# Token layers in another order, and sixteen attention iterations written out in a row

## The chip, the cores and the metric

The kernel runs on one core of a Trainium2 chip. The metric is the device time of one execution in microseconds (us). The engines of the core work beside each other and each takes its own instructions in order: PE is the matrix engine (PEld is its weight load), DVE the vector engine, ACT the scalar engine, POOL the GpSimd engine, and SP issues most DMA transfers. Engines meet only through semaphores: an instruction counts one up when it is done, and another engine waits for a count.

## The reference

Four layers over 4 sequences of 1024 tokens with 128 channels, each with a residual sum and a layer norm behind it:

```python
x = layernorm(x + attention(x))        # 16 heads of 8 channels, causal, linear position bias
x = layernorm(x + ffn(x))
x = layernorm(x + (x + scan(x)))       # the scan layer returns x + out itself
x = layernorm(x + experts(x))

def ffn(x):                            # ternary weights w, a scale s for each output
    h = silu((x @ w1) * s1) * ((x @ w2) * s2)      # 128 -> 512
    h = gelu((h @ h1) * sh1)                       # 512 -> 512, the first inner layer
    h = gelu((h @ h2) * sh2)                       # 512 -> 512, the second inner layer
    return (h @ w3) * s3                           # 512 -> 128

def scan(x):
    gate = sigmoid(x @ W_in[:128] + b);  val = x @ W_in[128:] + b
    b_t = gate * tanh(val @ W_s + b_s)
    h_t = (1 - gate_t) * h_(t-1) + b_t             # along 1024 tokens
    return h @ W_o + b_o

def experts(x):                        # one expert of 8 by argmax, and a shared one
    return geglu_shared(x) + geglu_e(x)[e = argmax(x @ Wg)]
```

## The kernel before, in words

The program has four stages, one after the other: `project` makes queries, keys and values; `attend` (L443) is the attention; `token_layers` (L931) does the output projection, the feed-forward layer, the scan layer, the shared expert and the sorting of tokens to experts; `experts` runs the eight experts over the sorted tokens.

**Attention.** It has 16 iterations (`ITERS`), one for each sequence and quad of four heads. `iterations` (L474) runs them: iteration 0 is written out, then a hardware loop (`Fori`) makes three passes over a body of four iterations, then iterations 13, 14 and 15 are written out. In a written-out iteration the number `i` is known when the program is built and every wait has a constant; in the loop it is a register. Every engine has its own copy of this order, so each engine has its own loop and its own return at the end of a pass. An iteration has twelve steps. In each step PE makes scores (L630), ACT takes the exponential (L713), POOL masks the diagonal tiles (L588), PE multiplies by the values (L647); between these PE makes score rows for the maximum of a later iteration (L609, L615) that DVE reduces (L735), and once in an iteration PE turns these maxima (L622). POOL begins each iteration with a copy of the values (`v_quad`, L578).

**Token layers.** 4096 tokens are 8 groups of 512. The work on a group is cut into tasks, and the list `TOKEN_STEP` (L830) is one step of a pipeline: `(stage, piece, lag)` says that in step u the task belongs to group u + lag. So a step holds the feed-forward layer of one group (lag 0), the first part of the next (lag 1), the scan layer of the one before (lag -1), and the shared expert and the sorting of the one before that (lag -2). All engines walk the same list in the same order, and each does its part of a task. Two steps make a body; two bodies are written out, a loop makes two passes of the body, and two more are written out (`bodies`, L886).

The stages that the change and the prediction speak of:

- `gate0` (4 pieces): PE makes a pair of products, ACT the silu, DVE the product of both. `split0`: ACT rounds the result to `hid_a`, POOL subtracts to get the rest (L1067).
- `hid1` (4 pieces, the first inner layer): PE makes 8 matmuls, ACT applies gelu twice (L1241), to an unrounded copy and to `hid_b`; POOL subtracts (L1070) to get the rest.
- `hid2` (4 pieces, the second inner layer): 8 matmuls for a quarter of the outputs, four on the rounded parts of `hid_b` and four on the rests (`hidden`, L1113). The first quarter waits for each part as it comes.
- `down`: 32 matmuls from hid2 to tokens. `norm_down`, pieces 0 to 6: on DVE the residual sum, statistics, a reciprocal root by three rounds of three small instructions (L242 to L244), and the scaling to `x2` (L247). `norm_mix` and `norm_scan` are the same for the attention output (`x1`) and the scan layer (`x3`).
- `turn1`, `turn2`, `turn3`: PE turns x1, x2, x3; ACT copies, DVE subtracts (L1331).
- `scan_in`: a pair of products, then on DVE a sum and two scalings (L1335 to L1338). `scan_mid`: two matmuls, a tanh, then on DVE a product (L1342) and the scan along the tokens (L1346). `scan_out`: 8 matmuls on the scanned state.
- `gate_s` (4 pieces), `down_s`: the shared expert; DVE's product goes to `hid_b_whole` (L1324). `route`, `rank`, `scatter`: the choice of the expert, the place of each token (DVE, L1353 to L1373), and POOL's four indirect DMAs that write the group out (L1057).

PSUM results stand in banks of four kinds (`BANK_OF`): one "turn" bank, one "tok" bank, two "pair" banks, two "hid" banks. A task that writes a bank waits until the earlier user of that bank has been read.

What the prediction's steps touch: `iterations` L474 to L481; `TOKEN_STEP` L830 to L841; `hidden` and `task` of PE L1113 to L1182; `rank` on DVE L1361 to L1373.

## Time and profile before

| what | value |
|---|---|
| median of 3 runs | 1101.4 us (1098.07 to 1102.59) |
| the profiled execution's own time | 1096.99 us |
| its span, first to last instruction | 1095.2 us |
| projection, then start of attention | to about 68 us |
| attention | to about 510 us |
| token layers | about 513 to 924 us |
| experts, to the end | about 937 to 1095 us |
| mean granted clock of PE | 0.932 |

How to read it: the span is that of one profiled execution, 1.8 us shorter than its own time; the stages follow one another, so what a stage saves comes off the time. Times in the rows below are us from the span's start.

### The profile page before, as it was taken

The numbers are of one execution on the slowest core, as the hardware profiler recorded it, in microseconds if no ns is written. First come the engines' busy times: TensorE is split into PE (matmuls) and PEld (weight loads), VectorE is DVE, ScalarE is ACT, GpSimd is POOL, SyncE is SP. The second block draws the span as 40 slices with busy tenths as digits, with TensorE's granted clock in tenths as the row PEclk, the third lists the DMA queues.
The fourth block names the chain that finished last, engine by engine and source line by source line (L and its number), as shares of the span: only waits on it lengthen the run. The fifth ranks groups of instructions, "written<-read, shape, count | busy, mean of one in ns | idle before, by whom it ended". The sixth has DMA issues, their size and how long they took to land. (4 is left out here: it accounts for less than half of the span.)

```text
span 1095.2 us, 23286 instructions
## 1 busy us (share of the span) xinstructions
PE 930.1 (85%) x6922; PEld 571.8 (52%) x6923; DVE 828.2 (76%) x2174; ACT 557.0 (51%) x861; POOL 315.3 (29%) x446
## 2 busy tenths in 40 slices
PE   6699999899998999986679998989988856589993
PEld 4333333334333333322457777777777645468882
DVE  5898999879997999968456788777787564267674
ACT  4306767667666767785443453534534411344441
POOL 5402222222222222242231324234232321232224
PEclk9658999989999999998798999999999986699997
DMA  4620111101110100034300000010000001312210
GB/s 161 222 78 15 32 32 33 35 30 32 32 33 32 32 32 32 2 117 159 109 1 10 24 7 31 1 29 29 1 21 1 20 20 49 135 43 66 62 44 29
DMA packets 30872, 51.20 MB, mean 47 GB/s; under 512 B 7576, under 2 KB 20376, under 8 KB 30384
## 3 DMA queue, kind: packets, MB, share of 16 engines
q1 hardware_dynamic: 27952, 43.04, 12.3%
q0 software_dynamic: 2816, 6.84, 1.7%
q8 instruction: 58, 0.95, 0.4%
q14 instruction: 46, 0.38, 0.1%
HBM read 34.36 MB, written 15.23 MB: 45 GB/s over the span
## 5 line engine op out<-in xcount | busy, mean ns | idle before, releaser
L713 ACT ACTIVATE probs<-ps_score 128x1024 f32<-128x1024 f32 (+3 forms) x384 | 290.6, 813 | 166.7 <-PE ps_score L630 165.4
L735 DVE TENSOR_REDUCE row_max<-ps_ring 128x1 f32<-128x512 f32 (+2 forms) x448 | 264.9, 644 | 33.5 <-PE ps_ring L609 22.2
L609 PE MATMUL ps_ring<-k_rows,q_rows 62*128 62x512 bf16 (+3 forms) x768 | 215.3, 353 | 21.6 <-DVE row_max L735 8.4
L588 POOL TENSOR_SCALAR_AFFINE_SELECT probs<-probs 128x256 f32<-128x256 f32 x256 | 106.2, 421 | 347.9 <-ACT probs L713 345.3
L647 PE MATMUL ps_out<-probs,v_quad 128*16 128x512 f32 (+3 forms) x1536 | 162.4, 495 | 1.2 <-ACT out_rows L702 0.7
L609 PEld LDWEIGHTS ps_ring<-k_rows,q_rows 62*128 62x128 bf16 x768 | 65.3, 95 | 186.3 <-DVE row_max L735 110.0
L630 PE MATMUL ps_score<-q_rows,k_rows 64*128 64x512 bf16 (+3 forms) x768 | 149.5, 335 | 15.3 <-issue 7.2
L735 DVE TENSOR_REDUCE row_max_late<-ps_ring 128x2 f32<-128x256 f32 (+2 forms) x192 | 103.6, 593 | 4.9 <-PE ps_ring L615 3.3
L1104 PE MATMUL ps_pair<-x_t,upper_parts 128*128 128x512 f32 x288 | 95.9, 423 | 11.0 <-DVE hid_b_whole L1324 6.9
L615 PE MATMUL ps_ring<-mask 64*128 64x64 bf16 x1024 | 97.7, 197 | 0.0
L615 PEld LDWEIGHTS ps_ring<-mask 64*128 64x128 bf16 x1024 | 83.9, 100 | 24.1 <-issue 6.9
L1067 POOL TENSOR_TENSOR hid_a<-gated,hid_a 128x512 fp32r<-128x512 f32 x32 | 40.4, 1282 | 140.2 <-ACT hid_a L1218 140.2
L1104 PE MATMUL ps_hid<-hid_b,upper_parts 128*128 128x512 f32 x256 | 67.8, 403 | 9.2 <-ACT hid_b L1241 5.7
L630 PEld LDWEIGHTS ps_score<-q_rows,k_rows 64*128 64x128 bf16 x768 | 50.4, 94 | 45.9 <-ACT probs L713 25.4
L1104 PE MATMUL ps_hid<-hid_a,upper_parts 128*128 128x512 f32 x256 | 70.8, 417 | 2.1 <-POOL hid_a L1067 1.5
L1104 PEld LDWEIGHTS ps_pair<-x_t,upper_parts 128*128 128x128 f32 x288 | 54.6, 197 | 30.0 <-DVE hid_b_whole L1324 9.8
L1070 POOL TENSOR_TENSOR hid_b<-unsplit,hid_b 128x512 fp32r<-128x512 f32 x32 | 43.3, 1355 | 67.1 <-ACT hid_b L1241 67.0
L1512 POOL DMA_INDIRECT out<-expert_normal,expert_out_ids x40 | 38.4, 961 | 78.9 <-DVE expert_normal L247 69.8
L1104 PEld LDWEIGHTS ps_hid<-hid_b,upper_parts 128*128 128x128 f32 x256 | 46.3, 188 | 24.5 <-ACT hid_b L1241 9.1
L1104 PEld LDWEIGHTS ps_hid<-hid_a,upper_parts 128*128 128x128 f32 x256 | 48.3, 193 | 17.5 <-issue 3.4
L1057 POOL DMA_INDIRECT slots<-group_slots,slot_at x32 | 31.4, 981 | 86.8 <-DVEq L1387 61.1
L1604 ACT ACTIVATE expert_hid_t<-expert_ps_h 128x512 f32<-128x512 f32 x40 | 23.9, 598 | 63.7 <-PE expert_ps_h L1546 63.7
(184 smaller groups left out, 1534.0 us busy)
## 6 DMA issues: line engine op xcount, KB each, us to landing
qk_parts<-probs SPq DMA_DIRECT2D x8, 768.0 KB, 5.7
expert_rows<-slots SPq DMA_DIRECT2D x40, 128.5 KB, 2.1
sb_e<-in_e SPq DMA_DIRECT2D x2, 2048.0 KB, 10.8
q_rows<-qk_parts SPq DMA_DIRECT2D x32, 96.0 KB
k_rows<-qk_parts SPq DMA_DIRECT2D x32, 96.0 KB
q_rows<-qk_parts SPq DMA_DIRECT2D x32, 64.0 KB
k_rows<-qk_parts SPq DMA_DIRECT2D x32, 64.0 KB
x_g<-in_x SPq DMA_DIRECT2D x8, 256.0 KB, 3.3
```

The costliest lines, as they stand in the source:

```text
L588: pool.affine_select(out=tile, in_=tile, compare_op=ALU.is_ge, fill=0.0, base=0, pattern=[[0, 2], [1, P]], channel_multiplier=-1).then_inc ...
L609: last = pe.matmul(out, q_rows[u][row(a, 0, MAX_ROWS), pair, qb * P:(qb + 1) * P], k_rows[u][row(a, 0, MAX_ROWS), pair, k0:k0 + nk], start ...
L615: last = pe.matmul(out[:, at:at + HALF], mask[row(a, 0, HALF), h, :], mask[row(a, 0, HALF), 2, 0:HALF], start=False, stop=h == 1)
L630: last = pe.matmul(ps_score[:, 2 * pair + a, span(s):GROUP], k_rows[u][row(a, 0, ROWS), pair, kb * P:(kb + 1) * P], q_rows[u][row(a, 0, RO ...
L647: last = pe.matmul(ps_out[32 * j:32 * j + VCOLS, span(s):GROUP], v_quad[u % 2][:, kb, j * VCOLS:(j + 1) * VCOLS], probs[:, s % (LAG + 1), ...
L713: act.activation(probs[:, s % (LAG + 1), 2 * pair:2 * pair + 2, span(s):GROUP], ps_score[:, 2 * pair:2 * pair + 2, span(s):GROUP], ACT.Exp ...
L735: dve.tensor_reduce(out, ps_ring[:, place[1], 0:len(heads) * nk].rearrange("p (m k) -> p m k", k=nk), axis=AX.X, op=ALU.max).then_inc(ring ...
L1057: pool.indirect_dma_start(n.slots[:, :], bass.IndirectOffsetOnAxis(slot_at[:, k:k + 1], 0), slots[:, k, :], None).then_inc(scattered, 16)
L1067: pool.tensor_tensor(hid_a[:, 1, m, :], gated[:, m % 2, :], hid_a[:, 0, m, :].bitcast(F32), ALU.subtract).then_inc(gated_split, 1)
L1070: pool.tensor_tensor(hid_b[:, 1, m, :], unsplit[:, m % 2, :], hid_b[:, 0, m, :].bitcast(F32), ALU.subtract).then_inc(hid_split, 1)
L1104: last = pe.matmul(out, (upper, lower)[weight][k][at], x[part], start=start and i == 0, stop=stop and i == len(parts) - 1)
L1512: pool.indirect_dma_start(n.out[:, :], bass.IndirectOffsetOnAxis(out_ids[:, k:k + 1], 0), normal[:, k, :], None).then_inc(scattered, 16)
```

## The change

In the attention the hardware loop goes: all iterations from 1 to 15 are written out. In the token layers the list of tasks is in another order: `down` of a group stands in the next step, behind the first piece of that group's successor in `gate0`; the pieces of `norm_down` come later between the shared expert's pieces and end before `rank`, where they ended behind it; the pieces of `norm_mix` all come before `scan_mid`, which moves behind the last piece of `hid1`; the pieces 0 and 1 of `hid2` stand together. PE makes these two quarters in one function, `hidden_two`: three rounded parts for each quarter, then the fourth for each, then the rests in the same way. On DVE `rank` gives its PSUM bank free after the last instruction that reads it, two instructions earlier. No instruction of computation is added or taken away.

```diff
--- before.py
+++ after.py
@@ -474,10 +474,7 @@
         def iterations(eng, body):
 
             body(0, 0)
-            with eng.Fori(0, ITERS // AHEAD - 1) as k:
-                for u in range(AHEAD):
-                    body(AHEAD * k + 1 + u, (1 + u) % AHEAD)
-            for i in range(ITERS - AHEAD + 1, ITERS):
+            for i in range(1, ITERS):
                 body(i, i % AHEAD)
 
         def known(i, value):
@@ -828,16 +825,16 @@
 
 
 TOKEN_STEP = (
-    ("norm_down", 0, -1), ("gate0", 0, 0), ("turn3", 0, -2), ("gate0", 1, 0), ("split0", 0, 0), ("norm_down", 1, -1),
-    ("split0", 1, 0), ("gate0", 2, 0), ("gate0", 3, 0), ("route", 0, -2), ("gate_s", 0, -2), ("norm_down", 2, -1),
-    ("split0", 2, 0), ("split0", 3, 0), ("gate_s", 1, -2), ("norm_down", 3, -1), ("attn", 0, 1), ("norm_down", 4, -1),
-    ("gate_s", 2, -2), ("gate_s", 3, -2), ("hid1", 0, 0), ("rank", 0, -2), ("norm_down", 5, -1), ("norm_down", 6, -1),
-    ("scatter", 0, -2), ("down_s", 0, -2), ("turn2", 0, -1), ("mix", 0, 1), ("norm_mix", 0, 1), ("norm_mix", 1, 1),
-    ("norm_mix", 2, 1), ("hid1", 1, 0), ("scan_in", 0, -1), ("hid1", 2, 0), ("scan_mid", 0, -1), ("norm_mix", 3, 1),
-    ("norm_mix", 4, 1), ("norm_mix", 5, 1), ("norm_mix", 6, 1), ("hid1", 3, 0), ("take", 0, 2), ("hid2", 0, 0),
-    ("scan_out", 0, -1), ("norm_scan", 0, -1), ("norm_scan", 1, -1), ("norm_scan", 2, -1), ("hid2", 1, 0),
+    ("gate0", 0, 0), ("down", 0, -1), ("norm_down", 0, -1), ("turn3", 0, -2), ("gate0", 1, 0), ("split0", 0, 0),
+    ("norm_down", 1, -1), ("split0", 1, 0), ("gate0", 2, 0), ("gate0", 3, 0), ("route", 0, -2), ("gate_s", 0, -2),
+    ("split0", 2, 0), ("split0", 3, 0), ("gate_s", 1, -2), ("norm_down", 2, -1), ("attn", 0, 1), ("gate_s", 2, -2),
+    ("norm_down", 3, -1), ("gate_s", 3, -2), ("hid1", 0, 0), ("norm_down", 4, -1), ("norm_down", 5, -1), ("norm_down", 6, -1),
+    ("rank", 0, -2), ("scatter", 0, -2), ("down_s", 0, -2), ("turn2", 0, -1), ("mix", 0, 1), ("norm_mix", 0, 1),
+    ("norm_mix", 1, 1), ("norm_mix", 2, 1), ("hid1", 1, 0), ("scan_in", 0, -1), ("hid1", 2, 0), ("norm_mix", 3, 1),
+    ("norm_mix", 4, 1), ("norm_mix", 5, 1), ("norm_mix", 6, 1), ("hid1", 3, 0), ("take", 0, 2), ("scan_mid", 0, -1),
+    ("hid2", 0, 0), ("hid2", 1, 0), ("scan_out", 0, -1), ("norm_scan", 0, -1), ("norm_scan", 1, -1), ("norm_scan", 2, -1),
     ("turn1", 0, 1), ("norm_scan", 3, -1), ("norm_scan", 4, -1), ("norm_scan", 5, -1), ("norm_scan", 6, -1),
-    ("hid2", 2, 0), ("hid2", 3, 0), ("down", 0, 0),
+    ("hid2", 2, 0), ("hid2", 3, 0),
 )
 
 BANK_OF = {"attn": "turn", "turn1": "turn", "turn2": "turn", "turn3": "turn",
@@ -1120,8 +1117,24 @@
                                         parts, part == 0 and i == 0, part == 1 and i == HT - 1)
                 last.then_inc(hid_made, 1)
 
+            def hidden_two(b, r, k, src, ready):
+
+                places = [(0, 0, range(HT - 1)), (1, 0, range(HT - 1)), (0, 0, (HT - 1,)), (1, 0, (HT - 1,)),
+                          (0, 1, range(HT - 1)), (1, 1, range(HT - 1)), (0, 1, (HT - 1,)), (1, 1, (HT - 1,))]
+                for m, part, tiles in places:
+                    if m == 1 and part == 0 and tiles[0] == 0:
+                        wait(pe, hid_free, before(b, r, "hid2", 1) - BANKS["hid"] + 1)
+                    for i in tiles:
+                        if m == 0:
+                            ready(part, i)
+                        last = products(ps_hid[:, bank(r, "hid2", m), :], k, (slice(None), i, slice(m * P, (m + 1) * P)),
+                                        (src[:, 0, i, :], src[:, 1, i, :]), (upper_of(k), LOWER)[part],
+                                        part == 0 and i == 0, part == 1 and i == HT - 1)
+                    if part == 1 and tiles[-1] == HT - 1:
+                        last.then_inc(hid_made, 1)
+
             def task(b, r, stage, m):
-                if stage not in BANK_OF:
+                if stage not in BANK_OF or (stage, m) == ("hid2", 1):
                     return
                 t, g, kind = 2 * b + r, r % 2, BANK_OF[stage]
                 q, part = bank(r, stage, m), slice(m * P, (m + 1) * P)
@@ -1156,8 +1169,12 @@
                 elif stage == "hid1":
                     hidden(m, q, "h1_t", hid_a, lambda part, i: pe.wait_ge((gated_upper, gated_split)[part], HT * t + i + 1))
                 elif stage == "hid2":
-                    hidden(m, q, "h2_t", hid_b, lambda part, i: pe.wait_ge(hid_split, HT * t + i + 1) if part else
-                           pe.wait_ge(hid_free, before(b, r, "hid1", i) + 1))
+                    ready = lambda part, i: (pe.wait_ge(hid_split, HT * t + i + 1) if part else
+                                             pe.wait_ge(hid_free, before(b, r, "hid1", i) + 1))
+                    if m == 0:
+                        hidden_two(b, r, "h2_t", hid_b, ready)
+                    else:
+                        hidden(m, q, "h2_t", hid_b, ready)
                 elif stage == "down":
                     pe.wait_ge(hid_free, before(b, r, "hid2", HT - 1) + 1)
                     if known(b) and t == 0:
@@ -1366,10 +1383,10 @@
                         link(dve.tensor_tensor(ends[g][:, k, :], last, all_of[:, k, :], ALU.add))
 
                     link(dve.tensor_tensor(where[:, :, :], ends[g][:, :, :], all_of, ALU.subtract))
-                    link(dve.tensor_tensor(where[:, :, :], where[:, :, :], ranks, ALU.add))
+                    dve.tensor_tensor(where[:, :, :], where[:, :, :], ranks, ALU.add).then_inc(turn_free, 1)
+                    dve.wait_ge(turn_free, use + 1)
                     link(dve.tensor_tensor(where[:, :, :], where[:, :, :], chosen[:, :, :], ALU.mult))
-                    dve.tensor_reduce(slot_sum[:, :], where[:, :, :], axis=AX.X, op=ALU.add).then_inc(turn_free, 1)
-                    dve.wait_ge(turn_free, use + 1)
+                    link(dve.tensor_reduce(slot_sum[:, :], where[:, :, :], axis=AX.X, op=ALU.add))
                     dve.tensor_copy(slot_at[:, :], slot_sum[:, :]).then_inc(placed, 1)
                     if known(b) and t == GROUPS - 1:
 
```

## Rows read from the trace of the kernel before

**Rows 1.** The page, part 1: busy us, share of the span, instructions.

```profile
PE 930.1 (85%) x6922; PEld 571.8 (52%) x6923; DVE 828.2 (76%) x2174; ACT 557.0 (51%) x861; POOL 315.3 (29%) x446
```

**Rows 2.** Timeline of PE in attention: start us, us, what [idle before, releaser].

```profile
220.51 0.61 PE L630 MATMUL ps_score<-q_rows,k_rows 64*128 64x512 bf16 x2 [3.71 <-issue]
...
331.01 0.39 PE L630 MATMUL ps_score<-q_rows,k_rows 64*128 64x512 bf16 x2 [3.50 <-issue]
```

**Rows 3.** Timeline of PE in attention, line 622, once in an iteration.

```profile
202.32 0.28 PE L622 MATMUL ps_ring<-eye,row_max 128*32 128x128 f32 x1
...
233.92 0.29 PE L622 MATMUL ps_ring<-eye,row_max 128*32 128x128 f32 x1
...
313.02 0.28 PE L622 MATMUL ps_ring<-eye,row_max 128*32 128x128 f32 x1
...
343.33 0.28 PE L622 MATMUL ps_ring<-eye,row_max 128*32 128x128 f32 x1
```

**Rows 4.** Timeline of POOL in attention, line 578, first of an iteration.

```profile
410.18 0.61 POOL L578 COPY v_quad<-values 128x512 f32 x1
...
436.54 0.61 POOL L578 COPY v_quad<-values 128x512 f32<-128x512 f32 x1
...
463.34 0.61 POOL L578 COPY v_quad<-values 128x512 f32<-128x512 f32 x1
```

**Rows 5.** Windows: us, PE, PEld, DVE, ACT, POOL busy (instructions), PEclk, DMA, GB/s.

```profile
689.61:734.97 45.36, 41.20 (x228) 33.36 (x228) 36.16 (x114) 20.53 (x34) 14.89 (x13) 1.00 0.07 18
```

**Rows 6.** Timeline of PE over one group's step of the token layers.

```profile
705.75 0.50 PE L1104 MATMUL ps_pair<-x_t,upper_parts 128*128 128x512 f32 x1 [1.15 <-DVE hid_b_whole L1324]
...
714.21 0.63 PE L1083 MATMUL ps_turn<-sb_eye,x 128*128 128x128 f32 x4 [0.94 <-DVE x L247]
...
717.63 0.40 PE L1104 MATMUL ps_pair<-x_t,upper_parts 128*128 128x512 f32 x1
...
723.56 0.84 PE L1104 MATMUL ps_hid<-hid_b,upper_parts 128*128 128x512 f32 x3
725.15 1.19 PE L1104 MATMUL ps_hid<-hid_b,upper_parts 128*128 128x512 f32 x4 [0.76 <-ACT hid_b L1241]
...
726.78 0.50 PE L1104 MATMUL ps_hid<-hid_b,upper_parts 128*128 128x512 f32 x1 [0.43 <-POOL hid_b L1070]
727.12 1.05 PE L1090 MATMUL ps_tok<-sb_wo_t,state 128*128 128x128 f32 x8
...
730.29 3.90 PE L1104 MATMUL ps_hid<-hid_b,upper_parts 128*128 128x512 f32 x16
734.97 3.84 PE L1090 MATMUL ps_tok<-sb_w_t,hid_whole 128*128 128x128 f32 x32 [0.78 <-ACT hid_whole L1246]
```

**Rows 7.** Timeline of DVE in the second half of that step.

```profile
722.03 0.41 DVE L1338 TENSOR_SCALAR activ<-activ 128x512 f32<-128x512 f32 x1
723.03 1.30 DVE L1342 TENSOR_TENSOR val<-activ 128x512 f32<-128x512 f32 x1 [0.59 <-ACT activ L1253]
724.37 1.28 DVE L1346 TENSOR_TENSOR_SCAN state<-kept,state,val 128x512 f32<-128x512 f32 x1
725.57 1.18 DVE L242 TENSOR_TENSOR rs<-rs 128x4 f32<-128x4 f32 x1
...
727.53 0.16 DVE L242 TENSOR_TENSOR rs<-rs 128x4 f32<-128x4 f32 x1
...
728.71 1.12 DVE L247 TENSOR_SCALAR x<-summed_x,moments,rs 128x128 f32<-128x128 f32 x4
729.95 0.69 DVE L1298 TENSOR_TENSOR summed_x<-ps_tok,sb_b_o 128x512 f32<-128x512 f32 x1
...
733.52 0.69 DVE L1331 TENSOR_TENSOR x_t<-ps_turn,x_t 128x512 fp32r<-128x512 f32 x1
```

**Rows 8.** Timeline of POOL in the same stretch.

```profile
725.18 1.55 POOL L1070 TENSOR_TENSOR hid_b<-unsplit,hid_b 128x512 fp32r<-128x512 f32 x1 [1.40 <-ACT hid_b L1241]
```

**Rows 9.** Groups by line: busy us, mean ns, idle us before them.

```profile
L1209 ACT ACT_TABLE_LOAD x16 | 20.5, 1283 | 0.3
```

## The prediction, made before the result was known

> **What bounds the kernel now.** I read the page's busy table first: PE is busy 85% of the span, DVE 76%, the others about half or less [rows 1]. With the matrix engine that full, a change pays only where PE stands idle, so I went on to the stages and asked in each what PE waits for. In attention the timeline of PE shows two long stops that name no other engine [rows 2], and an instruction that comes once in an iteration shows what they cost [rows 3]. In the token layers one group's step takes 45.36 us, of which PE works 41.20 at the full granted clock [rows 5]; the timeline shows five waits in it [rows 6], and the same five come back in the steps around it. So the chain there runs through PE with short detours over DVE, ACT and POOL, and what a reordering is worth is read from those five and from the waits that it makes anew.
>
> **Attention.** A steady iteration takes 436.54 - 410.18 = 26.36 us [rows 4]. The iterations that hold the two stops take 233.92 - 202.32 = 31.60 and 343.33 - 313.02 = 30.31 [rows 3]. These stops stand where a pass of the loop ends and the next begins; PE is idle 3.71 and 3.50 us [rows 2], and the first matmuls behind the first stop are slower too (0.61 against 0.39 for the same pair). Nothing else differs: the three iterations between two stops begin with the same transfers and have no stop. Written out, there is no return, so 5.24 + 3.95 = 9.2 us go.
>
> Against this stands the one steady iteration that is written out already, the thirteenth: 463.34 - 436.54 = 26.80 us, 0.44 more than in the loop [rows 4]. Part of that is leaving the loop, paid once; how much, no row tells. Twelve iterations change to this form. Bounds are 0 and 0.44 each; I take 0.30, nearer to the row, so 3.6 us come back. Attention gains 9.2 - 3.6 = 5.6 us, between 3.9 and 9.2.
>
> The Trainium skill (Runtime: NRT & Kernel Launch, section Instruction fetch mechanics) says that instructions are fetched ahead in order at a cost mostly hidden, and that a taken branch out of the part held makes the engine wait for a fetch. The two stops agree with its second half; by its first half a written-out iteration costs nothing, and the sum below would be 3.6 us lower. The 0.44 us of the thirteenth iteration is a row against that.
>
> **Token layers, what goes.** Sixteen matmuls in a row take 3.90 us and one takes 0.40, so they start (3.90 - 0.40)/15 = 0.233 apart [rows 6]. A matmul thus overlaps the next by 0.17, and an idle time that a row counts from its end delays the next start by 0.17 more.
>
> - The wait of 1.15 for `hid_b_whole`: the last shared-expert quarter needs the bank of the second, whose product stands on DVE behind the statistics of `norm_down`. The change puts that product first. 1.32 each, in six steps: 7.9.
> - The wait of 0.94 for x2 before `turn2`: `norm_down` now ends before `rank` begins. 1.11 each, in six steps: 6.7. (The first group's, several times as long, is not in the sum.)
> - The first quarter of `hid2` takes 727.12 - 723.56 = 3.56 us against 8 x 0.233 = 1.86: 1.70 lost to the two waits for hid_b. The fourth part came 725.15 - 723.56 = 1.59 after the quarter began. Now `scan_mid` lies between: from 717.63 to 723.56 there are 5.93 us with 22 matmuls of 0.233, so it has 0.80. With three parts of the first quarter that makes 1.50, and the second quarter's bank comes free with the same instruction, so at most 0.1 stays. The last rest came after 3.22 us; it is now wanted at 0.80 + 14 x 0.233 = 4.06. All eight groups: 13.6.
> - The wait of 0.78 before `down`: four matmuls of the next `gate0`, 0.93, now stand in front. 0.95 each, in seven groups (the last has no successor): 6.6. The silu of that piece now meets a table load of 1.28 [rows 9]; its result is wanted only behind `down`'s 3.84, which hides it. Without that cover it would cost about 1 us a step.
>
> Together 34.9 us. The moves carry no DMA of their own; POOL's four indirect DMAs stay between the first and second subtraction of `hid1`.
>
> **What comes in their place.** In the trace DVE did the product and the scan of `scan_mid` before the second half of `norm_mix`; now that half comes first. From the end of `scan_in`'s last scaling, 722.03 + 0.41 = 722.44, the string is 725.57 to 729.83 = 4.26 (`norm_mix`), then 1.30 and 1.28 [rows 7]: the state is there at 729.28. PE needs 5.93 for the four tasks from `scan_in`, as before, and 16 x 0.233 = 3.73 for the two quarters, so it wants `scan_out` at 717.63 + 9.66 = 727.29. A new wait of 2.0 us, in the six steps that hold all three tasks: 12.0. Queued behind it on PE are `turn1` and the rest of hid2, and DVE's `norm_scan` waits with it. From below: one of the small instructions took 1.18 where its like takes 0.16, until POOL's subtraction ended at 726.73 [rows 7, 8], and the product may have been held too; without such holds the wait is 0. From above: 3.5, if another subtraction of 1.55 falls whole into the string.
>
> The Trainium skill (SBUF — State Buffer, section Who interferes with whom) says that DVE and POOL share a pair of ports under an exclusive lock: of two such instructions the later one stands still until the earlier ends. The trace agrees: the held instruction ended at 726.75, 0.02 behind POOL's. By that rule every subtraction that moves beside the string counts whole, and the wait lies at its upper end; that is the second rival.
>
> `gate0` now follows hid2 at once and waits for `turn1`. DVE has 729.95 to 733.52 + 0.69, so 4.26, and can begin when `scan_out` ends, 1.05 after it starts: 5.31. PE arrives after 730.29 - 727.12 - 1.86 = 1.31 for `scan_out` and `turn1`, and 3.73: 5.04. A wait of 0.3, in six steps: 1.8 (0 to 6). `mix` waits for DVE's sum behind `rank`, which now has `norm_down` in front: I take 0.4 of the 0.94 that `turn2` lost, from 0 to 0.9; six steps: 2.4. The earlier release of the bank in `rank` then gates nothing and counts as 0; without it `turn2` could keep its 1.11.
>
> Net: 34.9 - 12.0 - 1.8 - 2.4 = 18.7 us. With attention 24.3. Against the profiled execution's own 1096.99 that is 1072.7; this execution is 4.4 us below the median of the runs shown, so against the median, 1101.4 - 24.3 = 1077 us.
>
> **Rivals.** First, DVE's string is not held and no wait at `scan_out` forms: for it, DVE is busy 36.16 of 45.36 us [rows 5] and has room; against it, POOL's subtractions follow the same `hid1` pieces as before. 12 us better: 1065. Second, the holds reach their upper end: 6 x 3.5 = 21 at `scan_out`, 9 worse: 1086. Third, the stops in attention are not the loop's return but a refetch of something else and stay: 1101.4 - 18.7 = 1083, or 1086 if the iterations also get longer; against it, there are two returns and two stops. Fourth, on the other side: the indirect DMAs, which come behind `rank`, start so late that all later subtractions slip, and the string at `scan_out` is held by each in turn while ACT waits for POOL before it can overwrite the unrounded copy. The kernel is slower than before by half a per cent once this wait reaches 2.0 + (24.3 + 5.5)/6 = 7.0 us a step; at 8 it is 1077 + 36 = 1113. For it speaks that POOL holds DVE at all; against it, that `rank` now starts less than 2 us later at most and POOL is busy only 14.89 of 45.36.
>
> **Chances.** Forecast 0.53, first rival 0.20, second 0.15, third 0.08, fourth 0.04. With every unknown at its better end the time is 1101.4 - 34.9 - 9.2 = 1057, at its worse end about that of before. For 8 in 10 I give 1063 to 1091. About half a per cent, 5.5 us, is what a measurement can tell here. Faster by more: 0.91, from all cases but the fourth and the tails of the second and third; within it 0.05; slower 0.04.
>
> **What would show it.** Right: no idle of over 2 us on PE in the iterations, their length 26.4 to 26.8; steps of about 43 us; no wait before the last shared-expert quarter, within hid2's first half or before `down`; a wait for the state before `scan_out` of 1 to 3.5 us, and short ones before `gate0` and `mix`. Wrong: iterations over 27.1, which give the 9.2 us back; steps of 45 us or more; subtractions of POOL late enough that hid2 waits for them.

## The result: 1088.1 us, less than half of the forecast gain, and the profile after

The changed kernel takes 1088.13 us (median of 6 runs, 1085.67 to 1091.88), the kernel before beside it 1099.65. The ratio is 0.9907, with a 95% interval of 0.9886 to 0.9929: 10 us faster, between 8 and 12.5. The forecast was 24. The profiled execution took 1086.95 us, its span is 1085.2.

The page's busy table of the changed kernel (line numbers in attention are 3 lower than before, and so are most of PE's and POOL's in the token layers; those of DVE and ACT there are 17 higher):

```profile
PE 930.1 (86%) x6922; PEld 577.8 (53%) x6923; DVE 823.7 (76%) x2174; ACT 554.3 (51%) x861; POOL 313.2 (29%) x446
```

PE's busy time is that of [rows 1] to the tenth, so in sum the gain is idle time. The stretches in which matmuls run slower, at a lower granted clock, are others than before, as shown below. In attention the timelines of PE and of POOL at the places of [rows 3] and [rows 4] read (start us, us):

```profile
202.94 0.27 PE L619 MATMUL ps_ring<-eye,row_max 128*32 128x128 f32 x1
...
229.39 0.27 PE L619 MATMUL ps_ring<-eye,row_max 128*32 128x128 f32 x1
```

```profile
402.25 0.61 POOL L575 COPY v_quad<-values 128x512 f32<-128x512 f32 x1
...
428.70 0.61 POOL L575 COPY v_quad<-values 128x512 f32<-128x512 f32 x1
...
455.42 0.61 POOL L575 COPY v_quad<-values 128x512 f32<-128x512 f32 x1
```

The iteration that held a stop takes 229.39 - 202.94 = 26.45 us where it took 31.60; the steady one 428.70 - 402.25 = 26.45 where it took 26.36; the thirteenth 455.42 - 428.70 = 26.72. The last turning of the maxima comes 474.91 - 466.99 = 7.9 us earlier, but the token layers begin only 513.79 - 507.31 = 6.5 us earlier. PE's first turn there, before and after:

```profile
513.79 1.11 PE L1083 MATMUL ps_turn<-sb_eye,attn 128*128 128x128 f32 x4 [3.28 <-DVEq L1387]
```

```profile
507.31 1.11 PE L1080 MATMUL ps_turn<-sb_eye,attn 128*128 128x128 f32 x4 [3.38 <-DVEq L1404]
```

In the changed kernel's last iteration the granted clock is 0.50 from 483.36 to 486.77; the kernel before has no such stretch there. From the first turn of the token layers to the last product into the token bank there were 923.41 - 513.79 = 409.6 us; now 914.00 - 507.31 = 406.7. So 2.9 us came from the token layers, where 18.7 were forecast.

Two neighbouring steps of the changed kernel, from one `down` to the next (windows, columns as in [rows 5]):

```profile
729.04:773.57 44.53, 40.61 (x229) 33.78 (x229) 34.85 (x111) 20.98 (x34) 14.72 (x13) 1.00 0.05 18
773.57:818.30 44.73, 41.91 (x229) 35.02 (x228) 35.42 (x116) 19.93 (x34) 14.19 (x12) 0.96 0.04 13
```

They are 44.5 and 44.7 us long instead of 45.36, not 43. The three steps before them take 46.0, 45.5 and 47.0, so the five together take 227.8 us where the kernel before has 226.3: the 2.9 us come from the first and the last groups, and the steady steps gained nothing. In the second of the two shown PE is busy 1.3 us longer with the same 229 matmuls, and the granted clock is below 1. The timeline of PE in it:

```profile
779.88 1.20 PE L1101 MATMUL ps_pair<-x_t,upper_parts 128*128 128x512 f32 x4 [0.30 <-DVE gated L1339]
...
794.67 0.66 PE L1080 MATMUL ps_turn<-sb_eye,x 128*128 128x128 f32 x4
795.98 1.16 PE L1087 MATMUL ps_tok<-sb_wo_t,attn_t 128*128 128x128 f32 x8 [0.65 <-DVE group_slots L1399]
...
804.36 4.33 PE L1101 MATMUL ps_hid<-hid_b,upper_parts 128*128 128x512 f32 x16
810.56 1.61 PE L1087 MATMUL ps_tok<-sb_wo_t,state 128*128 128x128 f32 x8 [1.87 <-DVE state L1363]
811.97 1.06 PE L1080 MATMUL ps_turn<-sb_eye,x 128*128 128x128 f32 x4
812.68 4.75 PE L1101 MATMUL ps_hid<-hid_b,upper_parts 128*128 128x512 f32 x16
817.27 1.10 PE L1101 MATMUL ps_pair<-x_t,upper_parts 128*128 128x512 f32 x4
```

The five waits of [rows 6] are gone from their places in this step (0.24 to 0.27 before `turn2` is left in three others). One wait of 1.87 us before `scan_out` (L1087 on the state) is new, and 0.65 before `mix`. Behind the new wait the matmuls are slower: turning x1 takes 1.06 where the step before has 0.60, the 16 of hid2 take 4.75 where it has 3.90. The same three lines in the step before, with as long a wait:

```profile
767.00 1.13 PE L1087 MATMUL ps_tok<-sb_wo_t,state 128*128 128x128 f32 x8 [2.16 <-DVE state L1363]
767.96 0.60 PE L1080 MATMUL ps_turn<-sb_eye,x 128*128 128x128 f32 x4
768.32 3.90 PE L1101 MATMUL ps_hid<-hid_b,upper_parts 128*128 128x512 f32 x16
```

Windows ahead of, in and behind the wait say why:

```profile
808.70:810.56 1.86, 0.00 (x0) 0.03 (x1) 1.68 (x2) 1.07 (x2) 0.00 (x0) 1.00 0.00 0
811.04:814.45 3.41, 3.41 (x14) 3.11 (x14) 2.10 (x6) 0.60 (x1) 0.00 (x0) 0.50 0.00 0
814.45:818.00 3.55, 3.55 (x17) 2.82 (x15) 2.86 (x18) 1.22 (x2) 0.00 (x0) 1.00 0.01 2
```

PE stood still from 808.70 to 810.56, and from 811.04 to 814.45 the granted clock is 0.50 (1.2 GHz); below, a stretch like this is called a low stretch. From scan_out's start to gate0's there are 817.27 - 810.56 = 6.71 us; in the step before, at the full clock, 767.00 to the end of hid2's 16 at 768.32 + 16 x 0.233 = 772.05 make 5.05. The stretch costs 1.66 us. There are six in the token layers that the kernel before has not: four of the six waits for the state have one behind them, one more stands behind a wait of 0.78 within gate0, and one in the last group.

### The profile page after: what moved, and what is told of

It reads as the page before. It is cut to its first block and busy times, and to the rows that moved or that the text cites. A ratio compares the mean times of both kernels' runs of the same rounds, so it can differ in the third digit from the quotient of the medians.

```text
span 1085.2 us, 21264 instructions
## 1 busy us (share of the span) xinstructions
PE 930.1 (86%) x6922; PEld 577.8 (53%) x6923; DVE 823.7 (76%) x2174; ACT 554.3 (51%) x861; POOL 313.2 (29%) x446
## 3 DMA queue, kind: packets, MB, share of 16 engines
q0 software_dynamic: 2816, 6.84, 1.8%
## 5 line engine op out<-in xcount | busy, mean ns | idle before, releaser
L606 PE MATMUL ps_ring<-k_rows,q_rows 62*128 62x512 bf16 (+3 forms) x768 | 211.9, 349 | 24.8 <-DVE row_max L732 10.5
L627 PE MATMUL ps_score<-q_rows,k_rows 64*128 64x512 bf16 (+3 forms) x768 | 146.4, 331 | 9.0 <-ACT probs L710 8.4
L1101 PE MATMUL ps_hid<-hid_b,upper_parts 128*128 128x512 f32 x256 | 70.2, 427 | 1.3 <-ACT hid_b L1258 1.2
L1101 PEld LDWEIGHTS ps_pair<-x_t,upper_parts 128*128 128x128 f32 x288 | 57.4, 205 | 22.8 <-DVE gated L1339 5.9
L1101 PE MATMUL ps_hid<-hid_a,upper_parts 128*128 128x512 f32 x256 | 66.2, 403 | 2.2 <-POOL hid_a L1064 1.5
L1246 ACT ACTIVATE x_t<-ps_turn 128x512 fp32r<-128x512 f32 x24 | 14.3, 598 | 94.9 <-PE ps_turn L1080 94.9
L1101 PEld LDWEIGHTS ps_hid<-hid_b,upper_parts 128*128 128x128 f32 x256 | 50.1, 201 | 17.3 <-ACT hid_b L1258 3.7
```

The lines of the kernel that those rows point to most:

```text
L606: last = pe.matmul(out, q_rows[u][row(a, 0, MAX_ROWS), pair, qb * P:(qb + 1) * P], k_rows[u][row(a, 0, MAX_ROWS), pair, k0:k0 + nk], start ...
L627: last = pe.matmul(ps_score[:, 2 * pair + a, span(s):GROUP], k_rows[u][row(a, 0, ROWS), pair, kb * P:(kb + 1) * P], q_rows[u][row(a, 0, RO ...
L1101: last = pe.matmul(out, (upper, lower)[weight][k][at], x[part], start=start and i == 0, stop=stop and i == len(parts) - 1)
```

## Experiments

Every kernel was timed in five rounds beside the kernel before. "x us less" below is 1 minus the ratio, times 1099.

### The parts alone

Attention loop put back in the changed kernel:

```diff
-            for i in range(1, ITERS):
+            with eng.Fori(0, ITERS // AHEAD - 1) as k:
+                for u in range(AHEAD):
+                    body(AHEAD * k + 1 + u, (1 + u) % AHEAD)
+            for i in range(ITERS - AHEAD + 1, ITERS):
                 body(i, i % AHEAD)
```

> The changed kernel with the attention loop put back (three passes over four iterations, as before); the token layers stay in the new order. Theory A, the two stops stood at the loop's returns and written-out iterations cost little: the stops come back, and the time is 7 to 8 us above the changed kernel's 1088.1, about 1096 (ratio to before about 0.997), because the last turning of maxima in attention came 474.91 - 466.99 = 7.9 us earlier in the changed kernel. The new order of the token layers alone is then worth only some 3 us. Rival, the stops have another cause than the return or the gain in attention is one of chance: 1088, and no stop at the returns.

Measured: 1094.55 us, ratio 0.9957 (0.9940 to 0.9973), 4.7 us less than before. The attention's part is 10.2 - 4.7 = 5.5 us, the token layers' 4.7; by the two intervals, each is known to about 2 or 3 us. The stop is back on PE's timeline:

```profile
219.76 0.61 PE L630 MATMUL ps_score<-q_rows,k_rows 64*128 64x512 bf16 x2 [3.77 <-issue]
```

Its token layers are those of the changed kernel and have the same five long waits for the state, 1.87 to 2.46 us; only two of them have a low stretch behind them. Two others stand behind waits of 0.39 and 0.31 within gate0.

The pieces of `norm_down` alone, in the kernel before (with the earlier release of rank's bank):

```diff
-    ... ("norm_down", 2, -1), ("split0", 2, 0), ("split0", 3, 0), ("gate_s", 1, -2), ("norm_down", 3, -1), ("attn", 0, 1),
-    ("norm_down", 4, -1), ("gate_s", 2, -2), ("gate_s", 3, -2), ("hid1", 0, 0), ("rank", 0, -2), ("norm_down", 5, -1), ("norm_down", 6, -1),
+    ... ("split0", 2, 0), ("split0", 3, 0), ("gate_s", 1, -2), ("norm_down", 2, -1), ("attn", 0, 1), ("gate_s", 2, -2), ("norm_down", 3, -1),
+    ("gate_s", 3, -2), ("hid1", 0, 0), ("norm_down", 4, -1), ("norm_down", 5, -1), ("norm_down", 6, -1), ("rank", 0, -2),
```

> The kernel before with one edit: the pieces of norm_down stand as in the changed kernel (after the shared expert's second and third piece and after hid1's first, all ahead of rank), and rank gives its bank free two instructions earlier. By the prediction's steps for it: 1.32 and 1.11 in each of six steps go and 0.4 comes for mix, 12 less than before's 1097.4 to 1099.5: about 1086. Rival: of the two waits 1.36 a step stays, as in the changed kernel (0.75 before mix and 0.27 before turn2, each with 0.17): 6 x 1.07 = 6 less, about 1092. Second rival, as in the run with two quarters together: the waits are one lateness of DVE, seen at several places, and what is gained early in the step is lost again before hid2: 1097.

Measured: 1090.48, ratio 0.9937 (0.9919 to 0.9955), 6.9 us less. The first rival holds: 0.24 to 0.28 before `turn2` and 0.65 to 0.79 before `mix` are left, and the steps take 44.1 us.

`down` alone, in the kernel before:

```diff
-    ("norm_down", 0, -1), ("gate0", 0, 0), ("turn3", 0, -2), ...
-    ("hid2", 2, 0), ("hid2", 3, 0), ("down", 0, 0),
+    ("gate0", 0, 0), ("down", 0, -1), ("norm_down", 0, -1), ("turn3", 0, -2), ...
+    ("hid2", 2, 0), ("hid2", 3, 0),
```

> The kernel before with one edit: down, with the first piece of norm_down behind it, stands behind the first piece of the next gate0. By the prediction's step for it, 0.95 us in each of seven groups, 6.6 less than before's 1099.5: about 1093. Rival: the first piece of gate0 then has to wait for turn1, or DVE's product for a silu behind the table load, and the statistics of norm_down come a microsecond later, so that turn2 waits a microsecond longer: the gain is given back, 1098 to 1100.

Measured: 1093.58, ratio 0.9970 (0.9959 to 0.9981), 3.3 us less: half of the step's 6.6. `down` no longer waits; the wait before the last piece of gate0, for the product of the second, grows from 0.14 to 0.38, and to 0.78 in one step.

Two quarters together alone, in the old order:

```diff
-    ("hid2", 0, 0), ("scan_out", 0, -1), ("norm_scan", 0, -1), ("norm_scan", 1, -1), ("norm_scan", 2, -1), ("hid2", 1, 0),
+    ("hid2", 0, 0), ("hid2", 1, 0), ("scan_out", 0, -1), ("norm_scan", 0, -1), ("norm_scan", 1, -1), ("norm_scan", 2, -1),
```

> The kernel before with one edit that counts: the first two quarters of hid2 are made together in the new function, and scan_out follows them (rank also gives its bank free two instructions earlier); scan_mid and everything else stay in the old order, the attention loop too. By the prediction's step for it, 1.70 us in each of eight groups less some 0.3 for the fourth part, which now has less cover: 11 less, about 1088. Rival, the wait only moves on: the same string of DVE sets turn1 (x1 from norm_mix) and the state, and PE, which arrives earlier, waits there instead: 3 to 5 less, 1095.

Measured: 1096.83, ratio 0.9996 (0.9982 to 1.0010): nothing, and less even than the rival said. Its timeline of PE:

```profile
768.86 3.26 PE L1104 MATMUL ps_hid<-hid_b,upper_parts 128*128 128x512 f32 x13 [0.75 <-ACT hid_b L1261]
771.95 1.06 PE L1090 MATMUL ps_tok<-sb_wo_t,state 128*128 128x128 f32 x8
773.53 0.66 PE L1083 MATMUL ps_turn<-sb_eye,x 128*128 128x128 f32 x4 [0.52 <-DVE x L247]
```

The wait for the rest has moved to `turn1`, which waits for x1, the end of DVE's string (L247); the steps are 45.34 to 45.39 us, as before.

### The wait before scan_out

`scan_mid` back at its old place, all else as changed:

```diff
-    ("hid1", 2, 0), ("norm_mix", 3, 1), ... ("hid1", 3, 0), ("take", 0, 2), ("scan_mid", 0, -1),
+    ("hid1", 2, 0), ("scan_mid", 0, -1), ("norm_mix", 3, 1), ... ("hid1", 3, 0), ("take", 0, 2),
```

> The changed kernel with scan_mid alone moved back to its old place, behind the third piece of hid1 and ahead of the second half of norm_mix. Theory C, the wait of 1.9 to 2.7 us before scan_out is what eats the gain, twice: by its length, and by the granted clock, which stands at 0.50 for 3.4 us behind it in five of the six steps (16 matmuls of hid2 then take 4.4 to 5.1 us in place of 3.9): the product and the scan come about 4.2 us earlier, the wait goes, no low stretch in the steady steps; hid2's first half waits some 0.2 us for the fourth part of hid_b. 6 x (2.3 + 1.6 - 0.2) = 22 us less, about 1066. Theory W, only the length counts and the low stretch costs nothing: 6 x 2.1 = 13 less, 1075. Rival D, DVE has no slack and the second half of norm_mix is then late for turn1: 1082 to 1088, with a new wait before turn1 or gate0.

Measured: 1077.62, ratio 0.9814 (0.9792 to 0.9835), 20.4 us less. So the move of `scan_mid` costs 10.2 us in the changed kernel. The expectation of 1066 was wrong by half: the wait for the state is gone, but others stand in its place, as its rival D said, and two low stretches stay, behind waits of 0.38 and 0.79 within gate0 (PE's timeline):

```profile
756.41 3.29 PE L1101 MATMUL ps_hid<-hid_b,upper_parts 128*128 128x512 f32 x13 [0.75 <-ACT hid_b L1258]
759.54 1.06 PE L1087 MATMUL ps_tok<-sb_wo_t,state 128*128 128x128 f32 x8
761.06 0.66 PE L1080 MATMUL ps_turn<-sb_eye,x 128*128 128x128 f32 x4 [0.47 <-DVE x L247]
```

Six matmuls to fill the wait:

```diff
+                    for i in range(6):
+                        pe.matmul(ps_tok[:, :], upper["h2_t"][:, i % HT, 0:P], hid_b[:, 0, i % HT, :], start=True, stop=True)
                     pe.wait_ge(state_made, t + 1)
```

> The changed kernel with six more matmuls (128x512, about 1.4 us) on PE between the wait for the bank and the wait for the state, ahead of scan_out; their result is overwritten by scan_out. PE then stands idle about 0.5 to 1.3 us there instead of 1.9 to 2.7, and the state comes when it came. Theory C, the granted clock falls because PE stood idle so long: the low stretches behind scan_out go, 5 x 1.6 = 8 us less, minus about 2 us in the two steps where nothing had to be waited for: 1082, although PE has 48 matmuls more to do. Theory W, the low stretch costs nothing, as something else sets the pace: 1088 to 1090. Rival, the clock falls for another reason: low stretches stay, 1088 to 1090.

Measured: 1082.63, ratio 0.9847 (0.9827 to 0.9868): 16.8 us less than before, 6.6 less than without the extra matmuls. Timeline of PE and, in the second fence, a window behind the wait:

```profile
672.52 1.52 PE L1188 MATMUL ps_tok<-hid_b,upper_parts 128*128 128x512 f32 x6
674.79 1.16 PE L1087 MATMUL ps_tok<-sb_wo_t,state 128*128 128x128 f32 x8 [0.75 <-DVE state L1365]
675.79 0.60 PE L1080 MATMUL ps_turn<-sb_eye,x 128*128 128x128 f32 x4
676.14 3.92 PE L1101 MATMUL ps_hid<-hid_b,upper_parts 128*128 128x512 f32 x16
```

```profile
674.83:678.50 3.67, 3.67 (x22) 3.27 (x23) 2.29 (x7) 0.82 (x2) 0.00 (x0) 1.00 0.00 0
```

In its step the state comes only 0.1 to 0.5 us earlier, PE has 48 matmuls more to do, and the kernel is faster: the clock stays at 1.00 (2.4 GHz) through all steady steps. It is not the one trace alone: the mean granted clock is 0.934 to 0.936 in all five executions, and 0.918 to 0.928 in the six of the changed kernel. Step by step, 44.8, 44.3, 45.4, 44.4 and 43.8 us stand against 46.0, 45.5, 47.0, 44.5 and 44.7; the one that gains nearly nothing (0.2) is the one that had no low stretch.

`turn1` ahead of `scan_out`, and in a second kernel hid2's third quarter too:

```diff
-    ("hid2", 1, 0), ("scan_out", 0, -1), ("norm_scan", 0, -1), ... ("turn1", 0, 1), ...
+    ("hid2", 1, 0), ("turn1", 0, 1), ("scan_out", 0, -1), ("norm_scan", 0, -1), ...
```

> The changed kernel with turn1 (the turning of x1, which is ready by then) ahead of scan_out, so that its 0.7 us on PE fall into the wait for the state. Theory C (a wait of over 1.9 us costs its length and a stretch at half the granted clock behind it): the wait shrinks to about 1.3 us, the short wait of gate0 for turn1 (0.35 in two steps) goes, and fewer low stretches follow: 6 x 0.8 + 5 x 1.4 = 12 less than 1088, about 1076. Theory W (only lengths count): 6 x 0.8 = 5 less, 1083. Rival: turn1's copy and subtraction now stand on ACT and DVE ahead of the scan layer's sum and delay it: 1088 or more.

Measured: 1080.43, ratio 0.9850 (0.9833 to 0.9867). The wait is 1.29 to 1.36 in the five steps, none with a low stretch behind it: 6.3 us less than the changed kernel, nearer to W's 5 than to C's 12. What C says of the clock is seen behind these waits, but not its price: `turn1`, earlier now, waits 0.22 to 0.61 for x1 itself, and low stretches are left within gate0 (behind a wait of 0.3) and in the last group.

> The changed kernel with turn1 and the third quarter of hid2 (8 matmuls, 1.9 us) ahead of scan_out. PE has 2.6 us of work of its own while the state is made, and the state is awaited for 1.9 to 2.7. Theory C: no wait for the state, no low stretch behind it: 6 x (2.3 + 0.2) + 5 x 1.5 = 22 less, about 1066. Rival: the bank of the third quarter, free only when ACT has read the first, takes the wait over (0.5 to 1 us), and norm_scan, 0.5 us later, makes turn3 of the next step late: 1076 to 1080.

Measured: 1076.42, ratio 0.9819 (0.9802 to 0.9836). No wait for the state is left (PE's timeline):

```profile
758.33 0.66 PE L1080 MATMUL ps_turn<-sb_eye,x 128*128 128x128 f32 x4 [0.22 <-DVE x L247]
758.74 2.08 PE L1101 MATMUL ps_hid<-hid_b,upper_parts 128*128 128x512 f32 x8
760.65 1.06 PE L1087 MATMUL ps_tok<-sb_wo_t,state 128*128 128x128 f32 x8
```

It is 9.7 us less than the changed kernel where 22 were expected. Steady steps take 42.1 to 43.5 us, but the one that holds the token loop's return takes 48.96: some 6.5 of the missing 12 us are there (below). Where the rest is stays open.

### Why the state is late

DVE in the changed kernel, and POOL beside it (timelines):

```profile
791.45 2.06 DVE L247 TENSOR_SCALAR x<-summed_x,moments,rs 128x128 f32<-128x128 f32 x4
...
803.76 1.17 DVE L243 TENSOR_TENSOR rs<-rs 128x4 f32<-128x4 f32 x1
...
805.56 1.20 DVE L244 SCALAR_TENSOR_TENSOR rs<-rs 128x4 f32<-128x4 f32 x1
...
808.41 0.68 DVE L1359 TENSOR_TENSOR val<-activ 128x512 f32<-128x512 f32 x1
809.13 1.28 DVE L1363 TENSOR_TENSOR_SCAN state<-kept,state,val 128x512 f32<-128x512 f32 x1
```

```profile
792.07 1.36 POOL L1067 TENSOR_TENSOR hid_b<-unsplit,hid_b 128x512 fp32r<-128x512 f32 x1 [4.72 <-ACT hid_b L1258]
...
803.63 1.28 POOL L1067 TENSOR_TENSOR hid_b<-unsplit,hid_b 128x512 fp32r<-128x512 f32 x1 [0.73 <-ACT hid_b L1258]
805.44 1.30 POOL L1067 TENSOR_TENSOR hid_b<-unsplit,hid_b 128x512 fp32r<-128x512 f32 x1 [0.54 <-ACT hid_b L1258]
```

Two instructions that take 0.16 us elsewhere take 1.17 and 1.20; they end at 804.93 and 806.76, POOL's subtractions at 804.91 and 806.74. The scaling to x2 (four instructions, 1.12 elsewhere) takes 2.06 beside a third, and ends at 793.51, 0.08 behind it. To test it, POOL's subtraction was cut; the rest for the second inner layer is left out for 504 of 512 columns:

```diff
+            pool.memset(hid_b[:, 1, :, :].bitcast(F32), 0.0)
...
-                    pool.tensor_tensor(hid_b[:, 1, m, :], unsplit[:, m % 2, :], hid_b[:, 0, m, :].bitcast(F32), ALU.subtract)
+                    pool.tensor_tensor(hid_b[:, 1, m, 0:8], unsplit[:, m % 2, 0:8], hid_b[:, 0, m, 0:8].bitcast(F32), ALU.subtract)
```

> The changed kernel with POOL's subtraction after each hid1 piece cut to 8 of 512 columns, so that the rest for the second inner layer is left out for the other columns (they hold zeros). Theory H, DVE's string before scan_out is late because two of its small instructions stand still until a subtraction of POOL ends (1.17 and 1.20 us for 0.16), and the scaling before rank likewise (2.06 for 1.12): all three shrink, the wait before scan_out goes from 2.3 to about 0.3 us, the wait of mix (0.7) goes, no low stretch follows: 6 x (2.0 + 0.7 + 1.5) = 25 us less, about 1063. Rival, the string is long in itself and not held: no instruction of DVE changes, about 1088.

Measured: 1062.82, ratio 0.9681 (0.9661 to 0.9701). DVE's same lines, and PE's scan_out:

```profile
742.83 0.16 DVE L243 TENSOR_TENSOR rs<-rs 128x4 f32<-128x4 f32 x1
...
743.62 0.16 DVE L244 SCALAR_TENSOR_TENSOR rs<-rs 128x4 f32<-128x4 f32 x1
...
747.05 1.22 DVE L1364 TENSOR_TENSOR_SCAN state<-kept,val 128x512 f32<-128x512 f32 x1
```

```profile
748.75 1.06 PE L1088 MATMUL ps_tok<-sb_wo_t,state 128*128 128x128 f32 x8
```

No hold, no wait for the state, steps of 41.1 to 42.7 us. The same cut in the kernel before:

> The kernel before with POOL's subtraction after each hid1 piece cut to 8 of 512 columns (the rest for the second inner layer is left out for the other columns). With the same cut the changed kernel takes 1062.8. Theory H, the new order would have brought what was forecast (18.7 us in the token layers, about 7 in the attention) if POOL did not hold DVE in the moved string: the old order gains little by the cut, 3 to 5 us, as its waits come from the order of DVE's work: about 1093, and the new order is 30 us better under the cut. Rival, holds cost both orders alike: the old order gains 20 to 25 too, about 1075, and the new order is worth some 12 under the cut as without it.

Measured: 1088.84, ratio 0.9915 (0.9892 to 0.9938): 9.3 us less than before, more than 3 to 5, far from 20. Under the cut the whole change is worth 35.1 - 9.3 = 25.8 us, of which 5.5 are attention: the new order brings 20 us where POOL does not hold DVE. The forecast had 18.7 with a hold of 2.0 us a step in it and, by its first rival, 30.7 without, so the cut does not give all of it back.

### The return of the token loop

In the step with the return DVE's first product for gate0 stands behind an idle time that names no engine (timeline of DVE, changed kernel):

```profile
686.17 0.75 DVE L1339 SCALAR_TENSOR_TENSOR gated<-ps_pair,sb_s,activ 128x512 f32<-128x512 f32 x1 [2.46 <-issue]
```

The edit, in the changed kernel and in the kernel before (and the same for the loop over `links`):

```diff
-            with eng.Fori(1, GROUPS // 2 - 1) as b:
+            for b in range(1, GROUPS // 2 - 1):
                 body(b)
```

> The changed kernel with one edit: the loop over the bodies of the token layers (two passes of two steps) is written out too. Theory L: in the new order the first task behind the loop's return is gate0, whose product on DVE PE needs at once; the step with the return took 47.02 us against 45.5 for those around it, with a wait of 0.78 for that product in place of 0.38 and a second stretch at half the granted clock. Written out, that step is like the others: 1.5 to 3 us less than 1088, about 1086. By the run with and without this loop in the further reordered kernel, 1076.2 against 1067.6, it could be up to 8. Rival: the return costs nothing here, 1088.

Measured: 1085.71, ratio 0.9871 (0.9852 to 0.9891), 4 us less than the changed kernel; the two intervals overlap, so the size is rough. The step falls from 47.0 to 45.1 us, its wait from 0.78 to 0.31. Of its five long waits for the state (1.87 to 2.43 us) three have a low stretch behind them, and two low stretches stand behind waits of 0.3 within gate0.

> The kernel before with the same edit. In the old order the step with the return took 45.36 us as the others, as norm_down's sum stands first in the list and nobody waits for it soon. Theory L: no difference, 1098 to 1100. Rival: written-out steps are cheaper in themselves: 1095 or less.

Measured: 1098.23, ratio 0.9998 (0.9986 to 1.0009). The old order pays nothing for the return.

### A better version

From the kernel with hid2's quarter ahead of scan_out, two more moves, and the loop written out:

```diff
-    ("turn3", 0, -2), ("gate0", 1, 0), ... ("split0", 2, 0), ("split0", 3, 0), ("gate_s", 1, -2), ("norm_down", 2, -1),
+    ("gate0", 1, 0), ("turn3", 0, -2), ... ("norm_down", 2, -1), ("split0", 2, 0), ("split0", 3, 0), ("gate_s", 1, -2),
```

> The kernel with turn1 and hid2's third quarter ahead of scan_out, and two more moves: turn3 behind the second piece of gate0, and the third piece of norm_down (number 2) ahead of split0's third, where DVE stood idle 0.7 us. Waits left there are 0.38 for the product of gate0, 0.3 for x3, 0.27 before turn2 and 0.75 before mix. Theory S, the scaling to x2 ends before POOL's first subtraction of hid1 begins, so it is not held (1.12 in place of 2.06) and these waits go: 6 x 1.7 = 10 less than 1076, about 1066. Rival, one string of DVE sets the step, and PE waits elsewhere (before the last shared-expert quarters, or for the state): 1074 to 1077.

Measured: 1076.15, ratio 0.9795 (0.9776 to 0.9814): the rival. The waits for x3 and before `turn2` went and that before `mix` fell to 0.35, but the one for the shared expert's product came back with 1.14. Its step with the return has the longest stop of DVE that the runs show:

```profile
682.62 0.75 DVE L1339 SCALAR_TENSOR_TENSOR gated<-ps_pair,sb_s,activ 128x512 f32<-128x512 f32 x1 [3.25 <-issue]
```

> The same with the token loop written out too (four bodies more in place of two passes). In the run with hid2's quarter first the step that holds the loop's return took 48.96 us, the steps around it 42.5: DVE's product for the first gate0 piece came 2.7 us late there, and the granted clock was 0.50 for 10 us. Theory L, the return costs this, as gate0 stands right behind it in the new order: 3 to 6 us less than the kernel with the loop, about 1062. Rival, written-out code costs as much elsewhere: no difference.

Measured: 1067.64, ratio 0.9720 (0.9705 to 0.9735): 8 us less than with the loop, more than expected. That step falls from 46.67 to 41.90, the others by 0 to 0.8.

> The kernel with turn1 and hid2's third quarter ahead of scan_out, turn3 behind the second piece of gate0, and the token loop written out; norm_down stands as in the changed kernel, so that the wait of 0.95 to 1.15 for the shared expert's product, which came back when its piece 2 was moved forward, goes, and those before turn2 and mix (0.27 and 0.75) come back. Theory S (waits add up): the same within 1 us as with that piece forward, 1067 to 1068. Rival: piece 2 forward cost DVE nothing, and the step is set elsewhere: 1067 too, but with waits that sum up to another number.

Measured: 1066.77, ratio 0.9706 (0.9690 to 0.9723), 32 us less than before and with nothing left out. One step (windows):

```profile
631.26:672.42 41.16, 40.19 (x229) 33.57 (x229) 34.97 (x115) 20.30 (x34) 14.76 (x13) 1.00 0.06 20
```

PE is busy 40.19 of 41.16 us. What is left in the kernel's steady steps is 0.66 before `mix` and 0.3 before `turn1`.

## Why the prediction missed, step by step

**Attention** came out at its number, partly by luck. Both stops are gone: 7.9 us up to the last turning of the maxima and 6.5 up to the token layers in the trace, 5.5 by the runs, 5.6 forecast. Its term for a written-out iteration was too dear: 0.09 us (26.45 against 26.36), not 0.30. Against that stands the low stretch in the last iteration, which the forecast did not have. It does not go with the written-out code: the run with the loop put back has it too, and the one with hid2's quarter ahead of scan_out has not. The row that I took as nearest, the thirteenth iteration, is long for its place: among written-out ones it still takes 26.72. The Trainium skill (Runtime: NRT & Kernel Launch, Instruction fetch mechanics), by which the cost of fetching straight code is mostly hidden, was nearer than my term. It also says that a taken branch out of the part held waits for a fetch; the stops of 2.46 and 3.25 us behind the token loop's return agree, though no run shows the fetch itself. My prediction did not price that return at all.

**What goes** in the token layers went as listed: the shared expert's 7.9, nearly all of hid2's 13.6 (waits of 0.68 and 0.48 stay in the first and the last group) and 6.6 before `down` are no longer at their places, but the wait before `turn2` is not all gone. (The list adds up to 34.8, not 34.9.)

**What comes.** The wait at `scan_out` came about as forecast: DVE's string sets it, held by POOL. In the step shown, the string took 810.41 - 803.53 = 6.88 us (6.84 forecast) and the wait 1.87 + 0.17 = 2.04 (2.0). That this fits so well is luck: norm_mix's half took 4.96 for the 4.26 forecast, with two small instructions held in place of one, and the product 0.68 for 1.30, as it is not held at its new place. In the five other steps the string takes 7.1 to 7.5. Over six steps it makes 12.4 + 6 x 0.17 = 13.4 us against 12.0. By the chain of the forecast this is 1.4 us of error. `turn2` and `mix` took 4.05 us of idle time in eight waits together, with 8 x 0.17 that is 5.4 against 2.4. The wait before the last piece of gate0 grew by 1.7 in all, which was not in the sum; `gate0` behind `turn1` cost 1.0 against 1.8.

**The step that failed** is the sum itself: it priced a wait by its length alone, and put the granted clock behind its new wait at nothing. Six stretches at half the granted clock are new in the token layers; the records of them add up to 20.5 us, at most 10.2 us of lost time. With them the sum closes: -34.8 + 13.4 + 5.4 + 1.7 + 1.0 + 10.2 = -3.1, and the trace has -2.9. So close a fit is chance, as 10.2 is an upper bound and some 1.5 us of hid2's waits stay. The low stretches are the largest part of the miss; next come `turn2` and `mix`, mis-sized by 3.0, then gate0's wait of 1.7 and the 1.4 at `scan_out`. The fill shows that the low stretches cost time and are tied to PE standing still: 6.6 us came back by giving PE more to do. Which wait brings one is open: one stands behind a wait of 0.78, one in the last group, where other kernels have it too, the wait of 2.16 had none, and in the two other traces with these waits they follow two and three of five.

The record before held the sign. Behind its two stops in attention the granted clock is 0.50 from 219.47 to 226.30 and from 332.11 to 335.52; the prediction read the slower matmuls there, counted them with the return, and did not ask whether its own new wait would bring the same.

The parts alone tell where in the change it lies. Together with its wait, the forecast had hid2's two quarters and the move of `scan_mid` as -13.6 + 12.0 = -1.6 us. The runs have -0.4 for the two quarters and +10.2 for the move. `norm_down` brought 6.9 where 12.2 was forecast, `down` 3.3 of 6.6. The 9.8 + 1.6 = 11.4 us at hid2 and `scan_mid` are the largest share, but the parts do not add up: these four, three of them in the old order and one in the new, sum to -0.4, and the token layers together have -4.7.

**The rivals.** The first, no hold of DVE, is seen in the run with the cut subtraction: the wait is gone. Its price is not: it had 30.7 us for the token layers, and under the cut, against the old order with the same cut, they gain 20. The second gave 1086 and the time lies near it, but not by its mechanism: the wait did not reach 3.5 us a step. That POOL holds DVE until its subtraction ends is shown by the 0.02 us between their ends in both cases above, and by the cut, under which both take 0.16. The Trainium skill (SBUF — State Buffer, Who interferes with whom) has it as an exclusive lock that the later of two instructions waits out, and the trace agrees. The third (stops that stay) and the fourth (a late scatter) fell: no stop is left, and POOL's first indirect DMA begins 796.77 - 788.67 = 8.10 us behind the start of hid1's first piece, where before it was 715.69 - 707.24 = 8.45.

Of the signs named, steps of 45 us or more came true against the forecast in three of the five; iterations over 27.1 and a late hid2 did not.

## What to carry to other kernels

In these traces five waits of about one microsecond were not the same as one of two: look at the granted clock behind every wait that a reordering gathers, and move a task that is ready (here the turn and a quarter of hid2) into it. Before a string moves on one engine, lay the instructions of the engine that holds it beside the new place, as the price is what falls together there, not the string's own length. And try parts alone: the parts that helped and the one that cost 10 us could not be told apart in the whole.

## What the runs showed of the hardware that was not expected

- A wait of PE for 1.87 to 2.73 us, with PE otherwise nearly always busy, was followed in four of five steps by a stretch at 1.2 GHz, which cost 1.66 us in the one worked out; in two other traces with these waits it followed two and three of five. With six extra matmuls in the wait no steady step had one. Some stood behind waits of 0.3 to 0.8 us, so the length of the one wait does not tell.
- DVE stood 2.24 (in the run with `down` alone) to 3.25 us behind the return of its loop, with no engine named, in a loop of two passes. Whether that costs anything depends on what stands first in the body: nothing in the old order (0.9998), about 4 us in the new one, 8 in the further reordered one.
